# First norm's modulations by column tiles: the front of an adaLN block on eight cores, with key tiles side by side and ones rows in eight-row parts

### What does this kernel compute?

```python
mod = (silu(c) @ wmod).reshape(2, 6, 1, 512)
sa, ca, ga, sb, cb, gb = (mod[:, i] for i in range(6))
ga = (2 * (ga >= 0) - 1) * maximum(abs(ga), 0.25)
gb = (2 * (gb >= 0) - 1) * maximum(abs(gb), 0.25)
h = layernorm(x) * (1 + ca) + sa
x = x + ga * attention(h, Wqkv, Wproj, bproj)     # 16 heads of 32
h = layernorm(x) * (1 + cb) + sb
x = x + gb * (down(silu(gate(h)) * up(h)))        # hidden size 1408, integer weights with scales
```

### What does the change do?

The two modulation vectors of the first norm are loaded as four column tiles of 128 columns, each with both vectors (`wfront`), in place of two whole vectors. Each column tile has its own partial sum, copy, sum and column write, and the feature tile of the first chunk that it belongs to is scaled, shifted, split and fed to the keys behind it. Both key tiles of the first chunk take each feature tile side by side, in two banks. The first chunk is loaded and normalized in two halves. The turn of the second chunk moves from behind the first pair of value tiles to behind the second. The low part of the value weights moves from GpSimd to VectorE. The loads are reordered: the first gate's modulation comes after the first restacks, the second chunk after the weights. The ones rows of the three later groups are written head by head between ScalarE's evacuations, in place of three whole groups at the start. The idle matmuls that keep TensorE's clock up ahead of the keys become fewer.

```diff
@@ -46,7 +46,7 @@
 
 
 
-USES = [("P", 0, CA), ("S", 0, CA), ("P", 0, SA), ("S", 0, SA), ("K", 0, 0), ("K", 0, 1), ("Q", 0, 0), ("V", 0, 0), ("V", 0, 1),
+USES = [("K", 0, 0), ("K", 0, 1), ("Q", 0, 0), ("V", 0, 0), ("V", 0, 1),
         ("K", 1, 0), ("K", 1, 1), ("V", 1, 0), ("P", 1, GA), ("V", 1, 1), ("P", 1, GB),
         ("K", 2, 0), ("K", 2, 1), ("Q", 2, 0), ("V", 2, 0), ("V", 2, 1), ("S", 2, GA), ("S", 2, GB),
         ("K", 3, 0), ("K", 3, 1), ("V", 3, 0), ("P", 3, CB), ("V", 3, 1), ("P", 3, SB)]
@@ -84,13 +84,17 @@
              ("Q", 2, 0): 3, ("V", 2, 0): 5, ("V", 2, 1): 5, ("S", 2, GA): 1, ("S", 2, GB): 1, ("K", 3, 0): 1,
              ("K", 3, 1): 2, ("V", 3, 0): 6, ("P", 3, CB): 2, ("V", 3, 1): 6, ("P", 3, SB): 2}
 
-TURN_X = (("V", 0, 0), ("V", 1, 0), ("K", 2, 1))
-SECOND_SPLIT = (("V", 0, 0), ("V", 1, 0), ("Q", 2, 0))
+TURN_X = (("V", 0, 1), ("V", 1, 0), ("K", 2, 1))
+SECOND_SPLIT = (("V", 0, 1), ("V", 1, 0), ("Q", 2, 0))
 
 VECTOR_SPLIT = 2
 
-STATS_AT = (None, ("V", 0, 0), ("V", 1, 0))
-NORM_AT = (("K", 1, 0), ("V", 1, 1))
+ONES_AT = [("Q", 0, 0), ("V", 0, 0), ("K", 1, 0), ("K", 1, 1), ("V", 1, 1), ("K", 2, 0),
+           ("Q", 2, 0), ("V", 2, 0), ("V", 2, 1), ("S", 2, GB), ("K", 3, 0), ("V", 3, 0)]
+assert len(ONES_AT) == (NG - 1) * HG
+
+STATS_AT = (("K", 0, 1), ("V", 0, 1), ("V", 1, 0))
+NORM_AT = (("Q", 0, 0), ("K", 1, 0), ("V", 1, 1))
 
 FIRST_TURN = ("K", 3, 0)
 TURN_AT = NKT // 2
@@ -155,6 +159,7 @@
     v, at_v = place("v", [P, NTOK // P, KV], FP32)
 
     wmod_sb, at_wmod = place("wmod_sb", [P, 2, KT, D], FP32)
+    front_sb, _ = place("front_sb", [P, KT, KT, 2 * P], FP32, at=at_wmod)
     probs, _ = place("probs", [P, PSLOTS, HG, OWN], FP32, at=at_wmod)
@@ -232,6 +237,10 @@
     x_loaded = [sem(f"x_loaded{i}") for i in range(2)]
     w_loaded = [sem(f"w_loaded{i}") for i in range(3)]
     wmod_loaded = [sem(f"wmod_loaded{i}") for i in range(2)]
+    first_half_loaded = sem("first_half_loaded")
+    front_loaded = [sem(f"front_loaded{jt}") for jt in range(KT)]
+    front_done, front_out, front_summed, front_ready, own_row_ready = (sem(n) for n in (
+        "front_done", "front_out", "front_summed", "front_ready", "own_row_ready"))
     ffn_loaded = [sem(f"ffn_loaded{j}") for j in range(3)]
     consts_ready, selectors_ready, pool_chain, dve_chain, cond_ready = (sem(n) for n in (
         "consts_ready", "selectors_ready", "pool_chain", "dve_chain", "cond_ready"))
@@ -384,26 +393,34 @@
             wait(sp, xT_ready, (ch - 1) * KT)
             sp.dma_start(xin[:, ch % 2, :, :], x[ch]).then_inc(x_loaded[ch % 2], 16)
 
+        def load_front(jt):
+            sp.dma_start(front_sb[:, jt, :, :], wfront[:, jt, :, :]).then_inc(front_loaded[jt], 16)
+
         def load_mod(n):
 
-            wait(sp, use_done, USE_AT[next(use for use in USES if use[0] == "P" and use[2] == n - 2)] + 1 if n >= 2 else 0)
-            sp.dma_start(wmod_sb[:, n % 2, :, :], wmod[n]).then_inc(wmod_loaded[n % 2], 16)
+            if n in (GA, GB):
+                sp.wait_ge(front_done, KT)
+            else:
+                sp.wait_ge(use_done, USE_AT[next(use for use in USES if use[0] == "P" and use[2] == n - 2)] + 1)
+            sp.dma_start(wmod_sb[:, n % 2, :, :], wmod[n - GA]).then_inc(wmod_loaded[n % 2], 16)
 
         def load_w(part):
             sp.dma_start(w_raw[:, part, :, :], (wk, wq, wv)[part]).then_inc(w_loaded[part], 16)
 
         sp.dma_start(cond_in[:, :, :], cT).then_inc(c_loaded, 16)
-        load_x(0)
-        load_mod(CA)
-        load_mod(SA)
+        sp.dma_start(xin[:, 0, 0:CT // 2, :], x[0][:, 0:CT // 2, :]).then_inc(first_half_loaded, 16)
+        sp.dma_start(xin[:, 0, CT // 2:CT, :], x[0][:, CT // 2:CT, :]).then_inc(x_loaded[0], 16)
+        load_front(0)
         load_w(KINDS.index("K"))
-        load_x(1)
+        for jt in range(1, KT):
+            load_front(jt)
         load_w(KINDS.index("Q"))
         load_w(KINDS.index("V"))
-        load_mod(GA)
+        load_x(1)
         load_x(2)
         restack_keys(sp, 0, range(2))
         restack_queries(sp, 0, range(1))
+        load_mod(GA)
         load_x(3)
         load_mod(GB)
         restack_keys(sp, 1, range(2))
@@ -450,9 +467,42 @@
                 mm = pe.matmul(bank[rows, :], cond[:, kt, :], wmod_sb[:, n % 2, kt, :], start=True, stop=True, tile_position=(0, HD * kt))
             return mm
 
+        def front_partial(jt):
+
+            pe.wait_ge(front_loaded[jt], 16)
+            wait(pe, front_out, jt)
+            for kt in range(KT):
+                rows = slice(HD * kt, HD * (kt + 1))
+                mm = pe.matmul(M[rows, 0, 0:2 * P], cond[:, kt, :], front_sb[:, jt, kt, :], start=True, stop=True, tile_position=(0, HD * kt))
+            mm.then_inc(front_done, 1)
+
+        def front_sum(jt):
+
+            pe.wait_ge(front_out, jt + 1)
+            wait(pe, front_ready, jt)
+            for n in (CA, SA):
+                mm = pe.matmul(M[:, 1, n * B:(n + 1) * B], partial[:, n, jt * P:(jt + 1) * P], quarter[:, 0:B], start=True, stop=True)
+            mm.then_inc(front_summed, 1)
+
+        def first_keys_high(kt):
+
+            pe.wait_ge(hT_hi_ready, kt + 1)
+            for i in range(NHG):
+                for w in (w_hi, w_lo):
+                    pe.matmul(A[:, i, :], w[0][:, kt, i * P:(i + 1) * P], hT_hi[0][:, kt, :], start=(kt == 0 and w is w_hi), stop=False)
+
+        def first_keys_low(kt):
+
+            pe.wait_ge(hT_lo_ready, kt + 1)
+            for i in range(NHG):
+                mm = pe.matmul(A[:, i, :], w_hi[0][:, kt, i * P:(i + 1) * P], hT_lo[0][:, kt, :], start=False, stop=(kt == KT - 1))
+                if kt == KT - 1:
+                    mm.then_inc(use_done, 1)
+
         def mod_sum(n, bank):
             if n in (GA, GB):
 
+                pe.wait_ge(own_row_ready, 1)
                 return pe.matmul(bank, own_row[:, :], partial[:, n % 2, :], start=True, stop=True)
 
             for jt in range(KT):
@@ -505,7 +555,7 @@
             wait(pe, bank_free[n % 2], n // 2)
             if kind == "P":
 
-                pe.wait_ge(wmod_loaded[i % 2], 16 * (i // 2 + 1))
+                pe.wait_ge(wmod_loaded[i % 2], 16 * (i // 2))
                 mm = mod_partial(i, bank)
             elif kind == "S":
                 wait_evacuated(pe, next(use for use in USES if use[0] == "P" and use[2] == i))
@@ -517,11 +567,7 @@
                     pe.wait_ge(w_lo_ready[part], 1)
                 if kind == "K":
 
-                    keys_high(n, range(KT // 2 if USES[n] == ("K", 0, 1) else 0, KT), rounds)
-                    if USES[n] == ("K", 0, 0):
-
-                        wait(pe, bank_free[(n + 1) % 2], (n + 1) // 2)
-                        keys_high(n + 1, range(KT // 2), rounds)
+                    keys_high(n, range(KT), rounds)
                     keys_low(n, rounds)
                     return
                 for tile in range(2):
@@ -580,10 +626,10 @@
             b, hg = g // NHG, g % NHG
             if kt == 0:
                 pe.wait_ge(mrow_ready, g + 1)
-                if g < NHG:
-                    pe.wait_ge(ones_ready, g + 1)
+                if g == 0:
+                    pe.wait_ge(ones_ready, 1)
                 else:
-                    pe.wait_ge(late_ones_ready, g + 1 - NHG)
+                    pe.wait_ge(late_ones_ready, g * HG)
 
             wait(pe, exp_done, u - 1)
             for h in range(HG):
@@ -655,21 +701,36 @@
                 pe.matmul(bank, ident[:, :], ident[:, :], start=True, stop=True)
 
         pe.wait_ge(consts_ready, 1)
-        keep_clock(24, M[:, 0, 0:P])
+        keep_clock(18, A[:, 0, 0:P])
         pe.wait_ge(cond_ready, 1)
-        pe.wait_ge(selectors_ready, 2)
-        keep_clock(9, M[:, 0, 0:P])
+        pe.wait_ge(selectors_ready, 1)
+        keep_clock(6, A[:, 0, 0:P])
+        front_partial(0)
+        keep_clock(2, A[:, 0, 0:P])
+        front_sum(0)
+        keep_clock(4, A[:, 0, 0:P])
+        turn_x(0, range(KT))
+        front_partial(1)
+        pe.wait_ge(w_hi_ready[0], 1)
+        pe.wait_ge(w_lo_ready[0], 1)
+        first_keys_high(0)
+        front_sum(1)
+        front_partial(2)
+        first_keys_low(0)
+        front_sum(2)
+        first_keys_high(1)
+        front_partial(3)
+        first_keys_low(1)
+        front_sum(3)
+        first_keys_high(2)
+        first_keys_low(2)
+        first_keys_high(3)
+        first_keys_low(3)
         for ch in range(NCH):
             uses = uses_of(ch)
             for i, use in enumerate(uses):
-                project(USE_AT[use])
-                if use in (("P", 0, CA), ("S", 0, CA)):
-                    keep_clock(2, M[:, 0, 0:P])
-                if use == ("P", 0, SA):
-                    turn_x(0, range(2))
-                if use == ("S", 0, SA):
-                    turn_x(0, range(2, KT))
-                    keep_clock(2, M[:, 0, 0:P])
+                if use[:2] != ("K", 0):
+                    project(USE_AT[use])
                 if use in TURN_X:
```

(142 more changed lines are left out.)

### What does the profiler show before the change?

How to read it: one execution, slowest core, us unless ns; L and a number is a source line. 1 busy time by engine, 2 the same in 40 slices (tenths; PEclk the granted TensorE clock), 3 DMA queues, 4 the chain that set the end, 5 groups by cost and what they waited for, 6 DMA issues and landing times.

```text
span 198.2 us, 4467 instructions; the slowest of 8 cores (196.2 to 198.2 us)
## 1 busy us (share of the span) xinstructions
PE 185.0 (93%) x1418; PEld 146.5 (74%) x1418; DVE 133.6 (67%) x263; ACT 94.4 (48%) x139; POOL 103.3 (52%) x95
## 2 busy tenths in 40 slices
PE   5999799997999999999979999998999989999990
PEld 5977489987767998786846656665676779999980
DVE  5462995879978488597869997979963884111123
ACT  3954732431941662352478477665647054412320
POOL 7920059024570449049379889999963233222212
PEclk9999999999999999999999999999999999999999
DMA  4999967999968398999978810792000000000003
GB/s 49 309 323 318 337 256 170 226 184 329 250 169 322 71 235 176 251 302 318 241 207 269 200 25 2 261 324 107 3 0 5 0 2 3 0 0 5 0 0 112
DMA packets 8920, 31.53 MB, mean 159 GB/s; under 512 B 2112, under 2 KB 3648, under 8 KB 7104
## 3 DMA queue, kind: packets, MB, share of 16 engines
q1 hardware_dynamic: 6192, 24.39, 41.5%
q10 hardware_dynamic: 1680, 4.21, 7.1%
q0 software_dynamic: 1024, 2.62, 5.7%
HBM read 22.82 MB, written 0.52 MB: 118 GB/s over the span
## 4 chain that ended last, share of the span: by engine, by line
PE 72%; DVE 7%; issue 6%; DMA 5%; POOL 4%; ACT 3%; ACTq 1%; DVEq 0%; POOLq 0%
PE S L744 8%; PE A L603 7%; PE S L590 7%; PE M L655 5%; PE M L754 5%; PE A L485 5%; DMA k_stack<-stage 5%; PE M L561 5%; PE A L476 3%; PE A L619 3%; PE A L477 3%; PE A L478 3%; PE S L470 3%; PE A L496 3%; POOL hT_lo L1232 2%
## 5 line engine op out<-in xcount | busy, mean ns | idle before, releaser
L1002 DVE TENSOR_REDUCE half_max<-M 128x1 f32<-128x512 f32 x64 | 42.1, 687 | 12.1 <-PE M L561 11.1
L1281 POOL TENSOR_TENSOR psum<-probs 128x1024 f32<-128x1024 f32 x15 | 35.7, 2389 | 5.1 <-ACT probs L917 3.8
L917 ACT ACTIVATE probs<-S 128x1024 f32<-128x1024 f32 x32 | 31.2, 1024 | 13.9 <-PE S L590 12.2
L561 PE MATMUL M<-k_stack,q_stack 96*128 96x512 f32 x64 | 26.0, 427 | 2.8 <-DVE half_max L1002 1.7
L590 PEld LDWEIGHTS S<-q_stack,k_stack 104*128 104x128 f32 x128 | 16.6, 190 | 5.4 <-issue 5.2
L590 PE MATMUL S<-q_stack,k_stack 104*128 104x256 f32 x128 | 19.6, 293 | 0.7 <-ACT probs L917 0.6
L1081 DVE TENSOR_SCALAR_CACHE_REDUCE ffn_w_r<-ffn_int 128x704 fp32r<-128x704 uint32 x24 | 20.1, 880 | 0.0
L603 PE MATMUL A<-probs,v 128*32 128x256 f32 x256 | 18.4, 385 | 0.6 <-issue 0.6
L744 PEld LDWEIGHTS S<-xs,ffn_w_r 128*128 128x128 f32 x144 | 18.3, 190 | 0.6
L744 PE MATMUL S<-xs,ffn_w_r 128*128 128x256 f32 x144 | 18.6, 282 | 0.0
L476 PE MATMUL A<-w_hi,hT_lo 128*128 128x256 f32 x64 | 18.2, 284 | 0.0
(11 more groups left out here) (141 smaller groups left out, 385.3 us busy)
## 6 DMA issues: line engine op xcount, KB each, us to landing
wmod_sb<-wmod SPq DMA_DIRECT2D x6, 1024.0 KB, 10.7
xin<-x SPq DMA_DIRECT2D x4, 1024.0 KB, 8.7
k_stack<-stage SPq DMA_DIRECT2D x28, 128.0 KB, 4.9
ffn_int<-wg ACTq DMA_DIRECT2D x1, 2816.0 KB, 16.0
ffn_int<-wu SPq DMA_DIRECT2D x1, 2816.0 KB, 12.3
ffn_int<-wd SPq DMA_DIRECT2D x1, 2816.0 KB, 13.7
k_stack<-stage POOLq DMA_DIRECT2D x16, 128.0 KB, 4.8
wp_raw<-wproj SPq DMA_DIRECT2D x1, 1024.0 KB, 7.5
```

Source lines behind the costliest of these rows:

```text
L561: pe.matmul(M[:, n % 2, :], q_stack[b][0:STACK, hg, h, qt * P:(qt + 1) * P], k_stack[b][0:STACK, hg, h, half * BANK:(half + 1) * BANK], st ...
L917: nc.scalar.activation(probs[:, u % PSLOTS, :, :].rearrange("p h t -> p (h t)"), S[:, u % 2 * 2:u % 2 * 2 + 2, :].rearrange("p h t -> p (h ...
L1002: nc.vector.tensor_reduce(half_max[:, g, h, qt, half:half + 1], M[:, n % 2, :], AX.X, ALU.max).then_inc(max_done, 1)
L1281: nc.gpsimd.tensor_tensor(psum2[:, j % 2, :, :], probs[:, 2 * j % PSLOTS, :, :], probs[:, (2 * j + 1) % PSLOTS, :, :], ALU.add).then_inc(p ...
```

### How long did it take before?

| | before |
|---|---|
| time, median of 3 | 201.07 us (200.97 to 202.14) |
| the profiled execution's own time | 199.78 us |
| its span, slowest core | 198.2 us |
| TensorE matmul busy | 185.0 us (93%) |
| VectorE busy | 133.6 us (67%) |
| ScalarE busy | 94.4 us (48%) |
| GpSimd busy | 103.3 us (52%) |
| chain that ended last, by engine | PE 72%, DVE 7%, issue 6%, DMA 5%, POOL 4%, ACT 3% |

### What was predicted before the run?

It took a chain of small pieces behind the loads, then TensorE's own stream, as the bound; -1.8 us at queries, +1.3 us exposed tiles and +0.5 us against some VectorE relief left about -0.3 us: 200.8 us, range 198.2 to 203.0 us.

### Faster or slower?

New time over old: 1.0448, so slower.

| | before | after |
|---|---|---|
| time, median | 201.02 us | 209.41 us |
| ratio | | 1.0448, 95% interval 1.0351 to 1.0544 |
| span of the slowest core | 198.2 us | 207.8 us |
| spans of the eight cores | 196.2 to 198.2 us | 202.3 to 207.8 us |
| TensorE matmul busy | 185.0 us | 186.6 us |

Times are medians over a kernel's executions; those in which the cores of one die ran over 1% longer at a lower granted clock, or which took over 1.5% more than the fastest, are left out of the ratios and their intervals.

A forecast was written before the change was run, and what follows sets the result against it.

The forecast's parts named there:

- the gain of the front: First chunk's keys, fed tile by tile at 2.2 to 2.5 us each, end about 2.3 us earlier; queries start 1.8 us earlier.
- the sum: Whole kernel: -1.8 us at the queries, +1.3 us exposed tiles, +0.5 us against some VectorE relief, leaving about -0.3 us.
- The step on the turn: Second chunk: turned behind all values near 34.3 us, low parts end near 40.1 us, VectorE's statistics start about 1 us later.
- 1.3 us for exposed tiles: Second chunk's key matmuls wait for tiles no longer hidden under value matmuls; 1.3 us added.
- the slower case of 203.3 us: VectorE's later chain carries through in full and ScalarE's parts delay evacuations: 203.3 us; slower by over 1% given 0.23.
- the same 5.8 us: Second chunk, turn to end of low parts: 33.25 to 39.05 us before, 5.8 us, assumed unchanged after the move.
- The remark that TensorE already waited for the maxima: Behind VectorE's chain of statistics, which begins at 38.97 us, TensorE already waits 1.7 us for the maxima.
- The term for the ones rows: ScalarE: twelve parts of 0.89 us a head between evacuations mostly fit its idle time, with perhaps 0.5 us of delay.

### Why was the prediction wrong?

- The outcome. The time went from 201.0 to 209.4 us, where 200.8 us was forecast, with 203.0 us as the upper bound. The main cause is that the second chunk's path (turn on TensorE, scaling on ScalarE, then split, statistics of the third chunk, normalization and first score maximum on VectorE) starts late: the first maximum moved from 46.2 to 52.6 us (median over the cores). All of those 6.4 us stayed to the end, and 1.7 us came on top: the last matmul moved by 8.1 us, from 192.6 to 200.7 us. With nine more idle matmuls, which kept TensorE's clock up at the front, the time was 207.1 us and the maximum came 5.9 us later than before, and the medians of that run split it: the first queries start 2.2 us later, the turn stands behind one more pair of value tiles (2.9 us), and ScalarE reaches the turned chunk 0.8 us later still.

- Two runs take the parts alone. In the kernel before, moving that turn alone cost 4.4 us (205.19 against 200.81 us). The new front alone, with everything behind it as in the kernel before and the nine more idle matmuls, cost 4.1 us (204.94 us), of which the order of 1 us is a loss of clock at 30 to 40 us on seven cores. The two do not add up: together, with the later loads and the ones rows, they cost 5.7 us. How the overlap divides stays open.

- The step that failed first is the gain of the front. The forecast had the first keys end near 25 us, 2.3 us earlier, at 2.2 to 2.5 us a column tile, and took 1.8 us off the sum at the queries. Instead the queries started 1.9 us later (29.5 against 27.6 us, medians over the cores). On the five cores of the changed kernel that kept a full clock the first keys ended at 26.1 to 28.2 us, median 27.2, so only 0.2 us earlier than before. With the nine more idle matmuls, which themselves hold back the first column tile on five cores, they ended at 28.1 us, 0.7 us later. The first turn did come earlier (14.9 against 16.6 us), but from there to the end of the keys it took 12.9 us instead of 10.7 us. The tiles were scaled 3.7, 2.4 and 3.0 us apart: each tile's partial sum stands in TensorE's order behind the transposes or the key matmuls of an earlier tile, and its sum waits for ScalarE's copy. The loads were not it, as the second to fourth tile had landed 1.1 us or more before their partial sums began, on every core of that kernel. The engines' durations were nearly right (0.78 us for a scaling, against 0.70 us); the waits between the engines were undersized. That another order would be faster is not shown. A kernel with the partial sums run ahead did not gain, but it lost the clock on seven cores.

- A wait was missing. The forecast had the queries start when their low weights are ready. Both key tiles now end together, so their evacuation has no matmuls over it, and TensorE waits 1.7 us for the first tile's bank. With the queries in a free bank the kernel took 206.18 us instead of 207.11 us, a difference that is not clear of the noise.

- The clock was missing. The forecast gave the fewer idle matmuls ahead of the first column tile no price. On three cores TensorE then stood idle for 2.0 to 3.3 us until that tile landed, and their granted clock fell to 0.50 (1.2 GHz). On one of them the 16 transposes took 3.62 us, where a core with a full clock took 1.94 us, and the first keys of the three ended at 29.7 to 30.8 us. The five cores that stood idle for 0.7 to 1.4 us kept a clock of 1.00. Nine more idle matmuls held the clock at 1.00 on all eight cores there and took the time from 209.41 to 207.11 us. The Trainium skill ("TensorE: Matmul & The Clock Gate", section "What's actually happening") says that the half clock is the default and that activity lifts it; these rows agree, core by core.

- The step on the turn had the right mechanism and a wrong size. It said that the turn comes later, that its tiles are no longer hidden under value matmuls, and that VectorE's statistics start about 1 us later. The sum had 1.3 us for exposed tiles, and the chain's delay was left to the slower case of 203.3 us. The 1 us came from netting the late turn against an early front. With the front late as well, the turn came 5.1 us later (38.5 against 33.4 us, with the clock held up) and the first maximum 5.9 us later. The forecast also took the time from the turn to the last low part as the same 5.8 us. It grew by 0.8 us, because ScalarE issues four transfers of the query restack ahead of the evacuation that the scaling now follows. Where the turn alone was moved, that was 1.5 of the 4.6 us at the first maximum. The remark that TensorE already waited for the maxima behind that chain was the sign to follow: a path that already ends the wait has no slack. From the first scaled tile to the first maximum it took 12.05 us on every core in the kernel before, in the changed one, and with the turn alone moved.

- The term for the ones rows is not settled. Each part took 1.05 us on ScalarE, not 0.89 us. Where the turn and VectorE's order were put back, one such part stood ahead of the first scaling and held it up by about that much. In the changed kernel itself none stands there, and no run took them away alone.

- Several changes hung on each other. With only the turn put back, the time rose to 213.16 us. ScalarE's share of the query restack was then issued among and behind three loads of 1 MB and took 10.1 us to land instead of 4.1 us, and TensorE waited 6.6 us for it.

### What carries over to other kernels?

Before an early stage is split finer to shorten it, write down the ring of engines that one piece goes through and the program order in which the next piece's work stands; the pace is the ring, not the sum of durations on the busiest engine. When two results are made side by side to end earlier, look for what used to hide the first one's evacuation. And before a piece is moved back "because TensorE has the same work anyway", follow what hangs on it on the other engines up to the next wait of TensorE. If that wait exists already, the move costs its full length, and more where it lands behind other work, such as DMA issues, in another engine's order.

### What did the runs show of the hardware?

The same program on eight cores had the first column tile usable between 9.9 and 12.4 us, and the granted clock turned that difference of 2.5 us into 4.7 us at the end of the first keys (26.1 to 30.8 us). With more idle matmuls in between, the cores' first keys ended within 1.2 us of each other (27.5 to 28.7 us), though none ended as early as four cores of the changed kernel did (26.1 to 27.5 us). The clock also fell later in several of these kernels, where TensorE waited on VectorE (0.91 over 50 to 70 us on three cores of the kernel with nine more idle matmuls). In the kernel before it did not fall ahead of 194 us. Other cores with the same waits kept it: core 4 of that kernel waited 1.7 us for a maximum and stayed at 1.00.

In these runs work placed behind DMA issues in ScalarE's instruction stream waited for them. In the kernel with only the turn moved four issues took 3.6 to 4.5 us, and the value evacuation behind them started 0.1 us after the last one ended on each of the eight cores. That was 1.5 us of the delay at the first maximum.
